# An eight-pair convolution and attention pipeline on one core: L0 products as four 64x64 fp32 tiles, five depthwise taps moved to TensorE, and a new order of steps

## The diff under test

- `BLOCKS` cuts the plane into three blocks of 16 rows and one of 8. `tiles` fills two PSUM banks for one block: for every term it issues four matmuls with 64x64 fp32 weights, one for each half of the block and each image. They take partitions 0 to 63 or 64 to 127 of the operand, and write the upper or the lower half of a bank; in the second bank the images change places, so that the four matmuls use four different quarters of the array. The readers of the second bank (`l0_convs` on ScalarE, `l0_add` on VectorE) take it in two instructions, one for each image.
- `l0_convs` and `l0_out` use `tiles`. `l0_out` has 16 terms: seven of `mk`, four of `diag7`, and five of the new `diag8`, which are the last five taps of the 25. VectorE runs the other 20.
- The order of the steps is new on all three engines: `gn3` of L3 and the first `heads` of the next step stand at the end of `body`; `gn2`, all seven `l3_out` and the first offset products stand ahead of the first `l0_out`; VectorE runs `l2_step` 0 before the first `l0_add`; in the aggregation `l2_off` stands between `agg_qk` and `agg_v`, and ScalarE's `l2_hats` behind `agg_v`.
- The memset of L1's border (`border1`) waits for the last `l0_out`.

```diff
@@ -71,10 +71,12 @@
 
 TURNS = CH // PX // 2
 KVR = -(-NK // 2)
-PA_TURNS = NCH + NG
-PA_L1 = PA_TURNS + NCH
+BLOCKS = [(0, RC), (2 * RC, RC), (4 * RC, RC), (6 * RC, RC // 2)]
+PA_TURNS = 2 * len(BLOCKS) + NG
+PA_L1 = PA_TURNS + 2 * len(BLOCKS)
 PA_BASE = PA_L1 + NCH + KVR
 PA_DEN = PA_BASE + NCH * (4 + TURNS)
+DEN_USE = (PA_DEN - TURNS + 1, PA_DEN + 2)
 PA_USES = PA_DEN + 2 + 2 * NCH
 PD_USES = 1 + 1 + 1 + 1 + 1 + 1 + NCH
 NWIN = NSUB // 2
...
-ROUNDS0, ROUNDS1 = 3, 6
-DVE_P_LINKS = 31
+T8_PE = 5
+T8_DVE = 25 - T8_PE
+DVE_P_LINKS = 6 + T8_DVE
...
+        diag8 = sb("diag8", [P, T8_PE, C])
...
-                pool.wait_ge(pa.full.sem, pa.full.at(p, PA_TURNS))
+                pool.wait_ge(pa.full.sem, pa.full.at(p, PA_L1))
...
+            def tiles(p, r, terms):
+
+                y0, n = BLOCKS[r]
+                pe.wait_ge(pa.free.sem, pa.free.at(p, A.freed(2)))
+                two = [A.bank() for half in range(2)]
+                settle(pe)
+                for k, (w, dy, dx, src) in enumerate(terms):
+                    for half in range(2):
+                        for im in range(2):
+                            ps, cs = (slice(i * C, (i + 1) * C) for i in (im, half ^ im))
+                            y = y0 + half * n + dy
+                            last = mm(rc(two[half][cs, 0:n * W], W), w[ps, ps] if w.shape[-1] == P else w[ps, :],
+                                      src[ps, y:y + n, dx:dx + W], start=(k == 0), stop=(k == len(terms) - 1))
+                        if k == len(terms) - 1:
+                            last.then_inc(pa.full.sem, 1)
...
             def l0_convs(p):
 
                 pe.wait_ge(h_ready[0].sem, h_ready[0].at(p))
-                for c in range(NCH):
-                    pe.wait_ge(pa.free.sem, pa.free.at(p, A.freed()))
-                    b = A.bank()
-                    for t in range(3):
-                        last = mm(rc(b[:, 0:CH], W), wt["w2_l"][:, t, :],
-                                  hp[:, L0R + RC * c:L0R + RC * c + RC, L0C - 1 + t:L0C - 1 + t + W],
-                                  start=(t == 0), stop=(t == 2))
-                    last.then_inc(pa.full.sem, 1)
+                for r in range(len(BLOCKS)):
+                    tiles(p, r, [(wt["w2_l"][:, t, :], L0R, L0C - 1 + t, hp) for t in range(3)])
...
-            def l0_out(p, c0, c1):
+            def l0_out(p, r):
 
                 pe.wait_ge(m_ready.sem, m_ready.at(p))
-                for c in range(c0, c1):
-                    pe.wait_ge(pa.free.sem, pa.free.at(p, A.freed()))
-                    b = A.bank()
-                    o_ = rc(b[:, 0:CH], W)
-                    for k in range(KT):
-                        mm(o_, mk[:, k, :], t2p[:, RC * c + k:RC * c + k + RC, T2C:T2C + W], start=(k == 0), stop=False)
-                    for n, k in enumerate((0, 1, 3, 4)):
-                        last = mm(o_, diag7[:, n, :], t2p[:, T2R + RC * c:T2R + RC * c + RC, k:k + W],
-                                  start=False, stop=(k == 4))
-                    last.then_inc(pa.full.sem, 1)
+                terms = [(mk[:, k, :], k, T2C, t2p) for k in range(KT)]
+                terms += [(diag7[:, n, :], T2R, k, t2p) for n, k in enumerate((0, 1, 3, 4))]
+                for n in range(T8_PE):
+                    a, b = divmod(T8_DVE + n, 5)
+                    terms.append((diag8[:, n, :], 2 * a, L0C - 4 + 2 * b, hp))
+                tiles(p, r, terms)
...
@@ -892,70 +905,70 @@
             tbias()
 
 
-            OFF_AT = {(0, 1): 2, (2, 1): 3}
+            OFF_AT = {1: 2, 3: 3}
 
             def head(p, v, u):
 
                 if v is not None:
-                    heads(v, 0)
-                if u is not None:
-                    gn3(u)
-                if v is not None:
                     heads(v, 1)
-                    for c in range(NCH):
+                    for c in range(4):
                         att_base(v, c)
                 if u is not None:
                     l3_centres(u)
+                if v is not None:
+                    for c in range(4, NCH):
+                        att_base(v, c)
+                if u is not None:
                     l3_through(u)
                 if v is not None:
                     l1_att(v)
                 if u is not None:
                     l3_dots(u)
-                    for g in range(7):
+                    for g in range(4):
                         l3_norm(u, g)
                 if p is not None:
                     gn0(p)
                 if u is not None:
-                    for g in range(7, 2 * NJ + 1):
+                    for g in range(4, 2 * NJ + 1):
                         l3_norm(u, g)
                 rounds = l0_convs(p) if p is not None else None
                 if p is not None:
-                    rounds(0, ROUNDS0)
+                    rounds(0, 4)
                 if u is not None:
                     l3_sums(u)
                 if p is not None:
-                    rounds(ROUNDS0, ROUNDS0 + 1)
+                    rounds(4, 5)
                 if u is not None:
                     l3_turn_sums(u)
                 if p is not None:
-                    rounds(ROUNDS0 + 1, ROUNDS0 + 2)
+                    rounds(5, 6)
                 if u is not None:
                     l3_project(u)
                 if p is not None:
-                    rounds(ROUNDS0 + 2, ROUNDS1)
+                    rounds(6, 8)
                 if u is not None:
                     l3_unproject(u)
-                if p is not None:
-                    rounds(ROUNDS1, NG)
-                if u is not None:
-                    l3_out(u, 0, 3)
+                if v is not None:
+                    gn2(v)
+                if u is not None:
+                    l3_out(u, 0, NCH)
+                if p is not None:
+                    rounds(8, NG)
+                if v is not None:
+                    l2_off(v, 0, 0)
                 if p is not None:
                     l0_turn_gram(p)
-                if u is not None:
-                    l3_out(u, 3, NCH)
-                if v is not None:
-                    gn2(v)
-                if p is not None:
-                    l0_out(p, 0, 2)
-                if v is not None:
-                    l2_off(v, 0, 0)
+                if v is not None:
                     l2_off(v, 0, 1)
                 if p is not None:
-                    l0_out(p, 2, NCH)
+                    l0_out(p, 0)
+                    l0_out(p, 1)
                 if v is not None:
                     l2_off(v, 1, 0)
                     l2_off(v, 1, 1)
                 if p is not None:
+                    l0_out(p, 2)
+                    l0_out(p, 3)
                     gn1(p)
 
             def body(p, v):
@@ -967,16 +980,20 @@
                 for c in range(NCH):
                     if p is not None:
                         agg_qk(p, c)
+                    if v is not None and c in OFF_AT:
+                        l2_off(v, OFF_AT[c], 0)
+                        l2_off(v, OFF_AT[c], 1)
+                    if p is not None:
+                        agg_v(p, c)
+                        ends.append(A.n)
                         if c >= 2:
                             agg_vk(p, c - 2)
-                        agg_v(p, c)
-                        ends.append(A.n)
                         if c >= 1:
                             agg_turn(p, c - 1, ends[c - 1])
-                    if v is not None and (c, 1) in OFF_AT:
-                        l2_off(v, OFF_AT[c, 1], 0)
-                        l2_off(v, OFF_AT[c, 1], 1)
-                if p is not None:
+                if v is not None:
+                    gn3(v)
+                if p is not None:
+                    heads(p, 0)
                     agg_vk(p, NCH - 2)
                     agg_turn(p, NCH - 1, ends[NCH - 1])
                     agg_vk(p, NCH - 1)
...
-                for c in range(NCH):
-                    act.wait_ge(pa.full.sem, pa.full.at(p, A.n + 1))
-                    b = A.bank()
-                    fn(t2p[:, T2R + RC * c:T2R + RC * c + RC, T2C:T2C + W], rc(b[:, 0:CH], W), ACT.Copy)\
-                        .then_inc(pa.free.sem, 1)
+                for y0, n in BLOCKS:
+                    for half in range(2):
+                        act.wait_ge(pa.full.sem, pa.full.at(p, A.n + 1))
+                        b = A.bank()
+                        y = T2R + y0 + half * n
+                        for im in range(2) if half else (None,):
+                            ps, cs = (slice(0, P),) * 2 if im is None else (slice(k * C, (k + 1) * C) for k in (im, 1 - im))
+                            last = fn(t2p[ps, y:y + n, T2C:T2C + W], rc(b[cs, 0:n * W], W), ACT.Copy)
+                        last.then_inc(pa.free.sem, 1)
 
             def l0_turns(p, n0, n1):
...
@@ -1175,43 +1196,41 @@
                         .then_inc(va.free.sem, 1)
 
 
-            OFF_AT = {(0, 1): 2, (2, 1): 3}
```

(209 more changed lines are left out.)

## The computation

```python
x = x + L0(_gn(x))   # convolution of rank 3, a Gram product, two depthwise convolutions
x = x + L1(_gn(x))   # linear attention with a 5x5 aggregation
x = x + L2(_gn(x))   # a learned warp
x = x + L3(_gn(x))   # clustering per head and fold

def L0(x):           # N, C, H, W = 16, 64, 56, 56
    xp = pad(x, width 6)
    t1 = stack([xp[..., 2 * k:2 * k + w] for k in range(7)], axis=2)
    t2 = conv(x, w2, (0, 1))                                   # 1x3, 64 -> 64 channels
    t3 = einsum('nakhw,nbhw->nakb', t1, x) / sqrt(h * w)       # the Gram product
    t4 = stack([pad(t2, height 3)[:, :, k:k + h, :] for k in range(7)], axis=2)
    t7 = conv(t2, w7, (0, 2), groups=c)                        # 1x5 depthwise
    t8 = conv(x, w8, (4, 4), dilation=(2, 2), groups=c)        # 5x5 depthwise, 25 taps
    t10 = einsum('nakb,nakhw->nbhw', p9w * p6w * t3, t4) / sqrt(c * 7)
    return t8 - (t10 - t7)
```

## Baseline

| | us |
|---|---|
| time, median of 3 (4465.02 to 4491.63) | 4479.25 |
| the profiled execution's own time | 4478.43 |
| its span | 4476.7 |
| PE (TensorE matmul) busy | 3565.0 (80%) |
| PEld (TensorE weight load) busy | 2231.7 (50%) |
| DVE (VectorE) busy | 3165.6 (71%) |
| ACT (ScalarE) busy | 1524.3 (34%) |
| POOL (GpSimd) busy | 212.2 (5%) |
| mean granted clock of TensorE, as a share of 2.4 GHz | 0.877 |

### Profiler output for the unedited kernel

How to read it: one execution, slowest core, us unless ns; L and a number is a source line. 1 busy time by engine, 2 the same in 40 slices (tenths; PEclk the granted TensorE clock), 3 DMA queues, 4 the chain that set the end, 5 groups by cost and what they waited for, 6 DMA issues and landing times.

```text
span 4476.7 us, 90667 instructions
## 1 busy us (share of the span) xinstructions
PE 3565.0 (80%) x37576; PEld 2231.7 (50%) x37576; DVE 3165.6 (71%) x5160; ACT 1524.3 (34%) x2249; POOL 212.2 (5%) x285
## 2 busy tenths in 40 slices
PE   3798689888888889978898988988898888887205
PEld 1365345554554545654555645545455545546104
DVE  6700789658994689748995489937896589942994
ACT  0121144323551245313542236413453134512421
POOL 0000000001000010000000010000100010000000
PEclk9899899979998899979998699988999899986656
DMA  1001000010001000010001000020000100010000
GB/s 40 0 2 30 19 1 2 19 44 15 2 3 48 15 15 2 17 48 15 1 2 40 24 15 2 2 63 15 1 2 17 47 15 2 3 48 15 1 0 29
DMA packets 27047, 76.49 MB, mean 17 GB/s; under 512 B 5600, under 2 KB 23392, under 8 KB 23392
## 3 DMA queue, kind: packets, MB, share of 16 engines
q1 hardware_dynamic: 26592, 70.26, 5.0%
HBM read 41.34 MB, written 16.06 MB: 13 GB/s over the span
## 4 chain that ended last, share of the span: by engine, by line
PE 60%; DVE 20%; ACT 9%; issue 8%; DMA 2%; SPq 1%; DVEq 0%; ACTq 0%
PE bank L633 19%; DVE xP L1385 7%; PE bank L569 6%; PE bank L743 5%; PE bank L650 5%; PE bank L571 4%; ACT arena_v L1131 3%; PE bank L786 3%; PE bank L516 2%; PE bank L796 2%; DVE arena_v L1549 2%; DVE arena_v L1541 2%; PE bank L711 1%; PE bank L603 1%; PE bank L692 1%
## 5 line engine op out<-in xcount | busy, mean ns | idle before, releaser
L633 PE MATMUL bank<-S,w_qk 64*128 64x448 f16 x8400 | 862.5, 365 | 80.7 <-ACT qa L1085 80.7
L1541 DVE TENSOR_TENSOR arena_v<-arena_v,hr_f 128x392 f32<-128x392 f32 x1600 | 872.9, 567 | 46.2 <-ACT arena_v L1135 26.8
L1549 DVE TENSOR_TENSOR arena_v<-arena_v 128x392 f32<-128x392 f32 x1280 | 725.1, 566 | 3.3
L1385 DVE SCALAR_TENSOR_TENSOR xP<-S,w_w_l,xP 128x3136 f32<-128x3136 f32 x200 | 696.6, 3483 | 32.8 <-ACT S L1014 24.5
L633 PEld LDWEIGHTS bank<-S,w_qk 64*128 64x128 f16 x8400 | 416.3, 96 | 514.2 <-ACT qa L1085 88.6
L743 PE MATMUL bank<-h,w_off 64*128 64x385 f16 (+3 forms) x3456 | 323.0, 345 | 194.0 <-ACT off L1119 189.4
L650 PE MATMUL bank<-S,w_v 64*64 64x224 f16 x16800 | 423.7, 257 | 4.0 <-issue 3.9
L650 PEld LDWEIGHTS bank<-S,w_v 64*64 64x64 f16 x16800 | 406.8, 106 | 18.3 <-issue 12.8
L1131 ACT ACTIVATE arena_v<-off,hatk 128x392 f32<-128x392 f32 x640 | 335.1, 609 | 90.5 <-DVEq L1624 89.3
L743 PEld LDWEIGHTS bank<-h,w_off 64*128 64x128 f16 x3456 | 178.0, 99 | 339.7 <-issue 161.9
L1073 ACT ACTIVATE qa<-bank,w_div 64x448 f32<-64x448 f32 x112 | 70.4, 629 | 736.2 <-PE bank L633 734.8
(11 more groups left out here) (202 smaller groups left out, 4183.3 us busy)
## 6 DMA issues: line engine op xcount, KB each, us to landing
S<-heads SPq DMA_DIRECT2D x112, 224.0 KB, 3.9
xP<-in_x SPq DMA_DIRECT2D x8, 1568.0 KB, 6.5
off<-xV SPq DMA_DIRECT2D x8, 1568.0 KB, 7.3
out<-off SPq DMA_DIRECT2D x8, 1568.0 KB, 5.8
heads<-qa SPq DMA_DIRECT2D x16, 196.0 KB, 2.2
hr_f<-in_off_l SPq DMA_DIRECT2D x1, 1152.0 KB, 5.4
p<-in_p_l SPq DMA_DIRECT2D x2, 112.0 KB, 2.8
w_w_l<-in_w_l SPq DMA_DIRECT2D x1, 192.0 KB, 2.3
```

The costliest lines, as they stand in the source:

```text
L633: last = mm(two[im], w_qk[ps, wl, t, :], st[ps, hl, RC * c + dy:RC * c + dy + RC, dx:dx + W], start=(t == 0 and n == 0), stop=(t == K5 * K ...
L1385: V.scalar_tensor_tensor(xr, hp[:, 2 * a:2 * a + H, L0C - 4 + 2 * b:L0C - 4 + 2 * b + W], wt["w8_l"][:, t:t + 1], xr, ALU.mult, ALU.add).t ...
L1541: op((ky, kx, "m"), V.tensor_tensor(rc(out, W), rc(wx[:, kx, :], W), hr[:, r0 + ky:r0 + ky + SUBR, kx:kx + W], ALU.mult))
L1549: op((ky, kx), V.tensor_tensor(row, row, wtmps[:, kx % 2], ALU.add))
```

## Expected

TensorE paces most of a step, VectorE the taps before the output product. 16 - 9 + 9 + 7 + 20 + 12 = 55 us a step, 330 over six, plus about 80 partial: 4070 us, 3930 to 4240.

## Timing with the edit

New time over old: 0.9588, so faster.

| | before | after |
|---|---|---|
| time, median of 4 each on the same chip, us | 4485.44 | 4298.65 (4293.35 to 4306.72) |
| ratio, 95% interval | | 0.9588 (0.9544 to 0.9631) |
| span of the profiled execution | 4476.7 | 4295.7 |
| PE / PEld / DVE / ACT busy | 3565.0 / 2231.7 / 3165.6 / 1524.3 | 3400.6 / 2160.1 / 3052.2 / 1537.9 |
| mean granted clock | 0.877 | 0.857 |

The kernel is 4.1% faster, not the 9.1% of the forecast, and 4298.65 us lies above its range.

What follows compares the result with a forecast made beforehand.

Steps and rivals of the forecast that it cites:

- fp32 tiles four at a time, 0.77 us a term for two chunks, w2 from 18 us to 9: Output and w2 products: 64x64 fp32 tiles run four at a time, two chunks a term in 0.77 us; w2 halves to 9.
- The rival that made the kernel slower: Output products: fp32 tiles do not overlap, output costs 170 us, kernel about 5050 us; chance of slower 0.03.
- w2's 9 us lie on the path, and 7 us of taps come off ahead of the output: Ahead of the output: w2's saving is on the path; of five VectorE taps dropped, 17 us, 7 count there.
- 16 us less of output products, 9 us of waiting for the third block: Output products: 59 us falls to 43, 16 less; the early warp step may hold the third block back some 9 us.
- 20 us in the aggregation: Aggregation: TensorE waits on ScalarE's hats; with the hats behind agg_v, 20 us a step come back.
- 12 us behind the aggregation: The 44 us behind the aggregation, partly serial latency: first heads and gn3 moved ahead should give 12 us a step.
- 80 us in the partial steps: Four partial steps, which hold less of the work: about 80 us saved in all, beside 330 over six full steps.

## Afterwards

### Why the prediction was wrong on the size

The forecast was 4070 us (3930 to 4240), from 55 us less in a full step and 80 us in the partial ones. Measured were 4298.65 us, and 25.4 us less in a step, in the mean of five steps in the middle. (The step of 527 us that the forecast names was the longest of the five; their mean was 515.4.)

The main cause of the measured gain is two independent parts. The aggregation's new order alone makes the kernel before 2.6% faster (4375.36 us), L0's tiles and taps alone 2.8% (4381.31 us), and both together 5.3% (4265.34 us). The whole change comes to 4.1% (4298.65 us), as the rest of its order costs 33 us.

The main cause of the shortfall lies between L3's norms and L0's output products. The forecast took 16 us off this way, 9 for w2 and 7 for taps. But VectorE's work sets it, up to the output's weights, which VectorE makes from the Gram matrix, and the new order put more of that work and more waits ahead of the weights: they came 79.1 us behind the norms, where they had come after 70.1. With what the same order gave back behind the output, 3 us came off. The other losses in a step are 8.5 us in L3's norms at a lower granted clock, 6 behind the aggregation and 2 in it; the partial steps lack 50 us in all.

- **fp32 tiles four at a time, 0.77 us a term for two chunks, w2 from 18 us to 9: right.** A block of 16 terms took 12.2 us, 0.76 us a term, and w2 10.0 us. The rival that made the kernel slower, tiles that do not overlap, is ruled out by the same rows. (Its 5050 us are some 40 short of its own terms: 170 for 43 us of output in eight pairs, on 4070, make about 5090.)
- **w2's 9 us lie on the path, and 7 us of taps come off ahead of the output: wrong, this is the main step that failed.** From the end of the norms to the output products it took 79.6 us before and 88.7 after. From the last output product to the next q product it took 12.4 us less, mainly as two offset products had been moved from behind the output to ahead of it. Together 3.3 us were saved where the forecast had 16. VectorE's work starts the output, and not TensorE's. With w2's products short, they are no longer in the chain, and all that they could give was VectorE's wait behind them, up to 7.4 us in a step: with the tiles and taps alone, in the old order, VectorE came from the norms' end to the output's weights in 63.6 us instead of 70.1. With the new order it took 79.1. Taps: VectorE had 13 between the end of the norms and the weights before, and 12 after, since three more had moved ahead of the end of the norms while the Gram matrix was read behind tap 17 instead of tap 15; that is 3.5 us and not 7. Against it, `gn2` and all seven `l3_out`, some 10 us on VectorE, were put ahead of the weights, and VectorE waited there for TensorE, 6.8 us for the Gram matrix's transposes behind an offset product of 6.1 us, and up to 4 and 1.7 us for two other products. The forecast had no term for what the new order puts ahead of the weights.
- **16 us less of output products, 9 us of waiting for the third block: right.** From the first to the last output product it took 70.8 us before and 63.7 after, 7.1 less, where the sum has 7. With VectorE's add of the first block moved back ahead of its first warp step, the stretch took 56.3 us: 14.5 less than before, and 7.4 less than with the late add, of which TensorE's own wait was 5.3. That the early warp step would hold the third block was foreseen; that moving one add would avoid it was not used, and it was worth 48 us of the kernel's time (4251.08 us). With five taps put back on VectorE the stretch took 12.6 us more, although TensorE had less to do, and the kernel 73 us more: behind the weights too, VectorE set the time.
- **20 us in the aggregation: right.** It took 17.8 us less in the whole change, and 18.6 less when its order alone was changed (199.8 to 181.2), because TensorE no longer waits for ScalarE's hats.
- **12 us behind the aggregation: mis-sized.** From the last `agg_qk` to the attention products 7.9 us were saved, and 2.1 lost up to the norms, so 5.8. No run changed this stretch alone.
- **TensorE's clock: not in the sum.** L3's norms took 39.1 us after and 30.6 before, at a mean granted clock of 0.53 and 0.73; that is 8.5 us a step. Both means are of one execution each, and before the change a single step took 27.8 to 39.2 us. The products of gn0, the next pair's first group norm, stand among the norms; putting them back to their old place left the norms at 39.2 us and the time at 4297.61. The norms were also longer than before with the tiles and taps alone (35.2 us) and with the two parts together (37.5), but only 32.4 with the aggregation's order alone. What decides the level at which the stage is entered stays open.
- **80 us in the partial steps: mis-sized.** The profiled spans differ by 181 us. The six full steps, from the second q product to the eighth, hold 151 of that (3089 to 2938 us), and the rest 30: 7 up to the second q product and 23 behind the eighth. In the first steps the new order loses what the products gain: with the two parts alone, without the rest of the order, the first three q products come 6, 18 and 27 us earlier than in the changed kernel.

### What to carry to other kernels

A product that gets shorter saves time only where it stays in the chain: list the chain as it will be with the new order, piece by piece, before a saving is counted. Here w2 fell by 8 us, and the work behind it came 6.5 us earlier, as another engine's work then set the start. A step that is moved is paid for in the place that it is moved to: with the new order the output's weights came 15.5 us later than with the old one, and the stretch behind the output took 18 us less (25.7 to 7.8). When a consumer's work list is reordered, look first at what frees the producer's buffers; one short add behind a 29 us block of other work cost 48 us here, more than a third of the 118 us that the tiles and taps brought. Parts of a change that act in different stages can be run apart, and here their ratios multiplied.

### What the runs showed of the hardware

Four 64x64 fp32 tiles of 448 columns took 0.76 us in the output products, the time of one 128x128 fp32 product of 448 columns there.

In a part of L3's norms TensorE's granted clock was 1.2 GHz, the lower of its two levels, although TensorE was busy most of the time. One row of each kernel, before and after:

```profile
1467.00:1494.60 27.60, 25.57 (x157) 22.80 (x157) 11.51 (x16) 11.30 (x16) 0.00 (x0) 0.81 0.00 1
```

```profile
1903.00:1943.00 40.00, 36.96 (x178) 32.07 (x182) 23.87 (x22) 12.28 (x17) 0.00 (x0) 0.63 0.00 1
```

Busy for 25.6 of 27.6 us the stage had a mean clock of 0.81, and busy for 37.0 of 40 us one of 0.63, with the same products. Both levels stand in the chain of the second row; four of the 224-column products took 0.84 us and then 1.65:

```profile
1909.11 0.84 PE bank L796 x4
...
1919.36 1.65 PE bank L796 x4
```

Between the two TensorE waited 2.7 us for ScalarE. But with gn0 back in its old place the granted clock was 0.50 from the start of the norms to their end in each of the five steps, so there the level had fallen before the stage began. The Trainium skill says in "TensorE: Matmul & The Clock Gate", section "What's actually happening", that the default state is throttled and that activity releases the throttle. These rows show both levels, and the lower one while TensorE was busy for more than nine tenths of the stage.
